# Residual products ahead of the loads, both expert choices added by diagonals on TensorE

## The edit

The residual `h` is multiplied by the identity as the first product into each tile's bank, ahead of the shared expert's rows, which then no longer start the accumulation. ScalarE makes a second diagonal, of the first choice's weights. Behind each load TensorE adds both choices by their diagonals. VectorE's five additions and their semaphore are gone. Six filler products (`keep_busy`, 128 x 128 of ones into a bank that nothing else needs) stand between the shared rows and the first results.

```diff
-        diag = sb("diag", [P, TILES, P])
+        diag = sb("diag", [P, 2, TILES, P])
...
 def rows_down(c, t):
...
-                row_bank_free(t)
                 l = mm3(ps[0:n, ROW_BANK[t], 0:D], [a[:, tcols(t)] for a in hidden_rows], [a[:, c % 2, :] for a in w3s],
-                        True, False)
+                        False, False)
...
-            def add_rest(t):
+            def residual(t):
+
+                n = TROWS[t]
+                row_bank_free(t)
+                nc.tensor.matmul(ps[0:n, ROW_BANK[t], 0:D], ident[0:n, 0:n], h[0:n, t, :], start=True, stop=False)
+
+            def add_results(t):
 
                 n = TROWS[t]
                 if t == 0:
                     pe.wait_ge(diag_ready, TILES)
                 pe.wait_ge(ld_y[t], 16)
-                nc.tensor.matmul(ps[0:n, ROW_BANK[t], 0:D], diag[0:n, t, 0:n], ygot[0:n, 1, t, :], start=False, stop=False)
-                pe.wait_ge(y_gate, t + 1)
-                nc.tensor.matmul(ps[0:n, ROW_BANK[t], 0:D], ident[0:n, 0:n], h[0:n, t, :],
-                                 start=False, stop=True).then_inc(pe_sum, 1)
+                for i in range(2):
+                    l = nc.tensor.matmul(ps[0:n, ROW_BANK[t], 0:D], diag[0:n, i, t, 0:n], ygot[0:n, i, t, :],
+                                         start=False, stop=i == 1)
+                l.then_inc(pe_sum, 1)
...
             up(EARLY + 1)
+            residual(0)
+            residual(1)
+            rows_down(last, 0)
+            rows_down(last, 1)
+            for t in range(2, TILES):
+                residual(t)
+            for t in range(2, TILES):
+                rows_down(last, t)
+            keep_busy(6, 1)
             for t in range(TILES):
-                rows_down(last, t)
-            for t in range(TILES):
-                add_rest(t)
+                add_results(t)
...
 def gate(t):
-                copy(diag[:, t, :], ident[:, :], prb[:, t, 3:4]).then_inc(diag_ready, 1)
+                copy(diag[:, 0, t, :], ident[:, :], prb[:, t, 2:3])
+                copy(diag[:, 1, t, :], ident[:, :], prb[:, t, 3:4]).then_inc(diag_ready, 1)
...
             for t in range(TILES):
-                y_first_choice(t)
-            for t in range(TILES):
                 sum_stats(t)
```

More of the change, by code:

```diff
@@ L311, in build @@
         diag_ready = sem("diag_ready")
-        y_gate = sem("y_gate")
         pe_rows = sem("pe_rows")
@@ L1710, in y_add @@
                 V.tensor_tensor(h[0:n, t, :], ps[0:n, Y_BANK[t], 0:D], h[0:n, t, :], ALU.add).then_inc(y_tok, 1)
[L1712 to L1716, removed]
             def sum_stats(t):
```

## The program it belongs to

```python
probs = softmax(top_logits)                       # two weights for each token
y = einsum('eth,ehc,te->tc', h, W3, w)            # the two chosen experts, weighted
hs = silu(xf @ Ws1) * (xf @ Ws2)                  # the shared expert
y = y + hs @ Ws3
h = layernorm(x + y)
```

## The kernel as it stood

| what | value |
|---|---|
| median of three runs | 322.79 us |
| the profiled execution's own time | 322.67 us |
| its span in the profile | 320.9 us |
| TensorE (PE) busy | 302.3 us, 94% |
| VectorE (DVE) busy | 224.1 us, 70% |
| ScalarE (ACT) busy | 165.6 us, 52% |
| granted TensorE clock, last two of 40 slices | 0.6 and 0.7 of full speed |

### Profiler output for the unedited kernel

The page is one execution under the profiler, slowest core; times in us unless marked ns, Lnnn a source line. Parts: engine busy times, 40 slices in busy tenths (PEclk is TensorE's granted clock), DMA queues, the critical chain, the costliest instruction groups (busy, mean ns, idle before and its releaser), DMA issues.

```text
span 320.9 us, 6544 instructions
## 1 busy us (share of the span) xinstructions
PE 302.3 (94%) x2273; PEld 288.9 (90%) x2273; DVE 224.1 (70%) x535; ACT 165.6 (52%) x369; POOL 151.9 (47%) x167
## 2 busy tenths in 40 slices
PE   7898989999999999999999999999979999999873
PEld 7888979999999999999999999888968999999861
DVE  2988586776567665676687856788759888884335
ACT  3753647555565555655546441556426777663200
POOL 2372327755767567675664656327402432232204
PEclk9999999999999999999999999999999999999967
DMA  7921797070520605205055001004411222210142
GB/s 251 305 103 50 200 301 257 8 265 0 178 97 6 266 0 172 98 8 196 1 178 216 2 0 36 0 2 151 137 43 36 78 70 71 80 52 34 49 149 74
DMA packets 17816, 33.85 MB, mean 106 GB/s; under 512 B 2780, under 2 KB 11548, under 8 KB 16764
## 3 DMA queue, kind: packets, MB, share of 16 engines
q1 hardware_dynamic: 16572, 30.21, 29.0%
q0 software_dynamic: 1216, 3.28, 2.7%
HBM read 26.91 MB, written 6.57 MB: 104 GB/s over the span
## 4 chain that ended last, share of the span: by engine, by line
PE 77%; DVE 12%; DMA 4%; issue 2%; POOL 2%; SPq 1%; ACT 1%; POOLq 0%; DVEq 0%
PE ps L419 18%; PE ps L421 15%; PE ps L420 15%; PE ps L831 7%; PE ps L550 7%; PE ps L521 5%; PE ps L573 3%; PE ps L429 3%; DMA region<-in_x 2%; PE ps L820 2%; DMA ygot<-result_scratch 1%; PE ps L535 1%; PE ps L784 1%; DVE bns L1212 1%; POOL rstd L1782 1%
## 5 line engine op out<-in xcount | busy, mean ns | idle before, releaser
L1899 POOL DMA_INDIRECT result_scratch<-yrow,slot x16 | 18.5, 1155 | 55.8 <-DVE yrow L1705 55.8
L419 PE MATMUL ps<-hT,qks 128*128 128x288 f32 x128 | 39.8, 311 | 0.0
L923 ACT ACTIVATE oT<-ps,cst 128x288 fp32r<-128x288 f32 x32 | 16.0, 501 | 43.2 <-PE ps L421 43.2
L420 PE MATMUL ps<-hT,qks 128*128 128x288 f32 x128 | 37.7, 295 | 0.0
L421 PE MATMUL ps<-hT,qks 128*128 128x288 f32 x128 | 37.7, 294 | 0.0
L923 ACT ACTIVATE qkT<-ps 128x288 f32<-128x288 f32 x64 | 26.0, 412 | 20.7 <-PE ps L421 20.7
L1815 POOL TENSOR_TENSOR prob<-prob,rsum 108x648 f32<-108x648 f32 x15 | 19.1, 1270 | 35.1 <-DVE rsum L1319 35.1
L1331 DVE SCALAR_TENSOR_TENSOR hx<-ps,rinv,hx 128x256 f32<-128x256 f32 (+1 forms) x40 | 19.2, 480 | 15.4 <-PE ps L421 11.2
L1655 DVE TENSOR_TENSOR weu<-we,weu 128x704 fp32r<-128x704 f32 x32 | 27.4, 890 | 0.6
L419 PE MATMUL ps<-weu,xcol 128*128 128x352 f32 x64 | 24.9, 389 | 0.9 <-DVE xcol L1682 0.9
L419 PE MATMUL ps<-os,oT 128*128 128x256 f32 (+1 forms) x80 | 24.5, 306 | 0.0
(11 more groups left out here) (204 smaller groups left out, 945.6 us busy)
## 6 DMA issues: line engine op xcount, KB each, us to landing
we<-in_wexp SPq DMA_DIRECT2D x8, 1088.0 KB, 5.7
qk_raw<-in_wqk SPq DMA_DIRECT2D x8, 512.0 KB, 7.0
slot_scratch<-zero SPq DMA_DIRECT2D x1, 2064.0 KB, 11.4
xrow<-slot_scratch SPq DMA_DIRECT2D x16, 129.0 KB, 2.1
v_raw<-in_wv SPq DMA_DIRECT2D x8, 256.0 KB, 2.8
o_raw<-in_wo SPq DMA_DIRECT2D x8, 256.0 KB, 3.2
region<-in_x SPq DMA_DIRECT2D x4, 384.0 KB, 6.4
r<-in_w SPq DMA_DIRECT2D x5, 256.0 KB, 2.8
```

What stands on the lines that cost most here:

```text
L419: nc.tensor.matmul(o, lhs[0], rhs[0], start=first, stop=False)
L420: nc.tensor.matmul(o, lhs[0], rhs[1], start=False, stop=False)
L923: return nc.scalar.activation(o, i, ACT.Copy, scale=scale)
L1899: G.indirect_dma_start(ys_dram, bass.IndirectOffsetOnAxis(slot[:, j:j + 1], 0), yrow[:, j % 3, :], None, bounds_check=2 * TOK + SLOTS - 1) ...
```

## Measured

Run time went down by 0.76%.

The changed kernel took 320.22 us (median of 8 runs, 319.53 to 321.93), the kernel before 322.95 us beside it (8 runs, 322.09 to 324.03). The ratio is 0.9924, with a 95% interval of 0.9902 to 0.9947: faster by 0.8%. The prediction said 320.2 us.

What follows compares the result with a forecast made beforehand. At the end VectorE was taken as the limit, five tiles in 6.1 us behind the last load, TensorE at half clock second. Ending the last normalisation near 315.8 instead of 318.4 gave 322.8 - 2.6 = 320.2 us, range 319.3 to 321.9.

Steps and rivals of the forecast that it cites:

- the clock would stay at full: TensorE ahead of the first loaded results: residual products and six fillers end close to 308 us; if it fell, 322.0 us.
- One reading under it: TensorE at the end, kernel before: idle all of 306 to 307 us, its clock at half from then on.
- The sum: End of the kernel: last normalisation ends near 315.8 instead of 318.4 us, store unchanged; 322.8 - 2.6 = 320.2 us.
- a little looser because loads arrive one by one: VectorE's five tiles at the end: they follow tile 0's sum at about 309.1 us, last normalisation ending near 315.8.
- its way to a slower kernel: Before the first load: fillers overrun it, clock falls, delayed products end a microsecond later, 323.3 us; chance of slower 0.04.
- the five added copies no cost: ScalarE in the expert stage: 0.32 us free ahead of the next silu, TensorE bounds that stage, so nothing.

## Review

### Why the prediction was right

**The main cause.** VectorE no longer starts its last stage behind the last load. Before, it added the first choice of all five tiles before it took any statistics, so tile 0, summed first, waited for tile 4's load: the first statistics came 9.49 us behind the issue of the last scatter, and come 6.80 us behind it now. With a wait for the last load put back in front of the statistics, and nothing else undone, the kernel took 323.04 us, ratio 0.9990 (0.9970 to 1.0011) to the kernel before: no gain could be told, though the additions were gone and the clock was at full. What its trace kept of the gain, 0.89 us of 2.34, is the fifth addition, 0.40 us, and a last load that landed about half a microsecond earlier in that execution.

The Trainium skill's page "TensorE: Matmul & The Clock Gate" says, in the section on the array's architecture ("Architectural detail"), that VectorE works strictly in the order of its queue. The trace agrees: in the kernel before with nine fillers put ahead of the loads, tile 0's sum was complete at 309.84 us, and its statistics began at 311.81 us, behind the fifth addition.

**The clock: a condition, not a cause by itself.** The prediction held that the clock would stay at full, and that otherwise the time would be about 322.0 us, because TensorE's products would then set the end and only 0.8 us would be left of the gain. One reading under it went too far: the kernel before did not stay at half clock from 307 us on. Its granted clock was 1.00 again from 314 us, so the last three of its ten products ran at full, as this stretch of it shows:

```profile
314.00:315.00 1.00, 1.00 (x6) 0.50 (x5) 0.97 (x4) 0.00 (x0) 0.61 (x2) 1.00 0.00 0
```

The kernel before with nine fillers had the clock at 1.00 and gained nothing (323.28 us, ratio 1.0003). The changed kernel without fillers and with the residual left out of the sum, where the clock was at 0.50 in both profiles, ended 15.26 and 15.75 us behind the issue of the last scatter, next to 15.67 us before; nine fillers added to it held 1.00 and ended at 13.60 us. From TensorE's first product behind the loads to the end it took 9.89 and 9.84 us at half clock and 7.89 us at full, so the clock is worth about 2.0 us there. Timed, it took 321.20 us and, in more runs, 321.99 us without the fillers and 320.88 us with them. The times alone do not part the two kernels cleanly, as not every execution had the half clock; the traces do.

**The sum.** The prediction had tile 0 summed at 309.1 us and the last normalisation over at 315.8 us, 6.36 and 13.06 us behind the last scatter, and 2.6 us saved. Measured: 6.80 and 13.33 us, and 2.34 us saved in that stretch of the trace; the medians differ by 2.73 us, and the ratio of 0.9924 stands for 2.45 us. That the median meets the 320.2 us to some hundredths is luck; the mechanism is not. The first result was multiplied 5.73 us behind the scatter in the profile after, where it had been 5.17 us in the one before; that covers tile 0's delay of 0.44 us, and most of it is the fillers (below). VectorE's five tiles took 6.53 us from the first statistics to the end, instead of 6.18 before and of 6.7 by the prediction's sum: a little looser because loads arrive one by one, as said. The wait that ended last there was for the third tile's load, which landed 7.98 us behind the scatter's issue. The rest of the difference of the two spans, 0.8 us, arose ahead of the last scatter, most of it in the first 20 us, and is not the change's.

**The fillers.** The prediction counted on the residual's products and the six fillers together to keep TensorE at work until about 308 us. They did, and longer than was meant: the first load had landed near 307.1 us, and TensorE came to it at 307.67, behind the fillers. So the overrun that the prediction named as its way to a slower kernel, fillers that are still at work when the first load lands, did come, by about half a microsecond. It cost tile 0 about 0.4 us and not the end, which hung on the third tile's load, and the clock did not fall as that rival had it. Nor were the fillers needed in the execution that was profiled without them: TensorE then waited 1.13 us, the clock stayed at 1.00, and the ratio was 0.9924 as with them. The residual's products, moved into the wait, were enough there. Whether the fillers help in other executions is open.

**ScalarE.** The prediction gave the five added copies no cost. The idle time ahead of the silu, 0.32 us, was used up, and the silu of one step, which shares its time with another copy, came 0.18 us late. From the silu behind the first of these copies to the silu behind the fifth it still took 15.09 us, before and after.

### What to carry to other kernels

When an engine that works in order waits for the last of several transfers and then does work that each transfer alone would have released, move that wait off the engine; here the gain hangs on that, and it gives TensorE work of VectorE's that it has time for. Bringing VectorE's additions and statistics into the order of arrival might do the same; no run here tried it. Then look at which engine limits next, and in which clock: a faster clock gave nothing that could be told while VectorE's order bound, and about 2.0 us of the trace as soon as it did not. Work that is needed anyway, moved into a wait ahead of a load, can keep the clock up without fillers, as it did in the one execution profiled so; fillers that outlast the wait, as here by half a microsecond, hold up the first result.

### What was not expected

The granted clock does not follow the length of a wait alone. In the kernel before it fell to half about 1.0 us after TensorE's last product; in the two profiles of the changed kernel with neither the residual's products nor fillers, about 1.5 and 2.0 us after it. In the changed kernel without fillers a wait of 1.13 us left it at full. And in that same execution it fell in the middle of work, at 209.4 us or so, after more than three microseconds in which TensorE was busy throughout and a partly idle stretch before them, as the busy time by stretch shows:

```profile
204.00:206.00 2.00, 1.31 (x10) 1.07 (x11) 1.97 (x7) 0.82 (x3) 1.41 (x3) 1.00 0.00 0
206.00:207.00 1.00, 1.00 (x10) 1.00 (x8) 0.46 (x2) 1.00 (x1) 0.00 (x0) 1.00 0.00 0
207.00:208.00 1.00, 1.00 (x10) 0.91 (x10) 0.29 (x2) 0.79 (x3) 0.00 (x0) 1.00 0.00 0
208.00:209.00 1.00, 1.00 (x13) 1.00 (x13) 0.80 (x2) 0.99 (x2) 0.00 (x0) 1.00 0.00 0
209.00:210.00 1.00, 1.00 (x8) 0.97 (x7) 0.86 (x9) 0.40 (x1) 0.00 (x0) 0.72 0.06 16
210.00:211.00 1.00, 1.00 (x6) 0.94 (x5) 0.95 (x13) 0.00 (x0) 0.62 (x1) 0.50 0.00 0
```

The Trainium skill's page "TensorE: Matmul & The Clock Gate", Part 1 ("What you observe"), says of the clock's rise in steady matmul work that its moment varies from run to run. No run here shows that rise by itself. What the runs show is that executions of one kernel differ: the changed kernel's mean granted clock lay between 0.988 and 0.998 over its eight runs, and the two lowest, 0.988 and 0.992, belong to the two longest times, 321.93 and 321.68 us.

The start varies too. The first rows of `h` were stored at 18.85 us in one profiled execution (the changed kernel's) and at 21.39 us in another (with the wait for the last load put back), although nothing there differs between the kernels (in the latter execution the clock had fallen to half between 15 and 16 us). That is about as much as the change is worth, so two single spans say little here; a mark behind the noise, such as the last scatter, made single traces comparable.
